# A ViT tower on one NeuronCore: the patch embedding as three single-pass products of high and low parts, with weights standing

**Profile.** How to read it: one execution, slowest core, us unless ns; L and a number is a source line. 1 busy time by engine, 2 the same in 40 slices (tenths; PEclk the granted TensorE clock), 3 DMA queues, 4 the chain that set the end, 5 groups by cost and what they waited for, 6 DMA issues and landing times.

```text
span 1010.1 us, 32976 instructions
## 1 busy us (share of the span) xinstructions
PE 991.9 (98%) x12607; PEld 936.1 (93%) x12607; DVE 713.6 (71%) x2227; ACT 708.6 (70%) x1525; POOL 227.4 (23%) x255
## 2 busy tenths in 40 slices
PE   7999999999999999999999999989999999999998
PEld 5899999999999999999999999987999999999997
DVE  2667666666766666666667777766788888888886
ACT  2666666676666667667667666775788888888885
POOL 3232333323233332223332222351000000000000
PEclk9999999999999999999999999999999999999999
DMA  9844424433441433243313330001011111111111
GB/s 172 127 85 106 85 50 85 88 80 68 88 83 36 85 70 78 50 85 74 78 43 73 81 68 13 13 12 29 17 49 38 44 48 46 33 48 48 41 39 52
DMA packets 120899, 63.36 MB, mean 63 GB/s; under 512 B 97180, under 2 KB 120505, under 8 KB 120761
## 3 DMA queue, kind: packets, MB, share of 16 engines
q1 hardware_dynamic: 120472, 60.98, 29.0%
q10 hardware_dynamic: 288, 0.46, 0.2%
HBM read 48.58 MB, written 12.85 MB: 61 GB/s over the span
## 4 chain that ended last, share of the span: by engine, by line
PE 95%; DVE 1%; ACT 1%; DMA 1%; SPq 1%; issue 0%; POOL 0%; DVEq 0%; ACTq 0%
PE bank L838 13%; PE bank L787 10%; PE bank L789 10%; PE bank L788 10%; PE bank L969 9%; PE bank L825 6%; PE s_ps L898 5%; PE bank L926 5%; PE bank L1094 4%; PE bank L911 4%; PE bank L885 3%; PE s_ps L789 2%; PE s_ps L787 2%; PE s_ps L788 2%; PE bank L886 2%; PE bank L887 2%
## 5 line engine op out<-in xcount | busy, mean ns | idle before, releaser
L730 ACT ACTIVATE g<-bank,b_col 128x392 f32<-128x392 f32 x256 | 150.6, 589 | 56.8 <-PE bank L789 45.7
L525 POOL TENSOR_TENSOR sm<-sm,smax 128x512 f32<-128x512 f32 x98 | 100.3, 1044 | 383.1 <-DVE smax L1212 383.1
L1400 DVE TENSOR_TENSOR g_lo<-g,g_hi 128x392 fp32r<-128x392 f32 x192 | 108.4, 565 | 53.4 <-ACT g_hi L738 50.7
L660 ACT ACTIVATE pT<-bank 128x512 f32<-128x512 f32 x98 | 58.3, 595 | 118.5 <-PE bank L911 118.5
L838 PE MATMUL bank<-twT,xT 128*128 128x128 f32 x1176 | 140.0, 275 | 1.3 <-ACT xT L614 1.3
L838 PEld LDWEIGHTS bank<-twT,xT 128*128 128x128 f32 x1176 | 135.4, 192 | 1.9 <-ACT xT L614 1.5
L638 ACT ACTIVATE qk<-bank 128x512 f32<-128x512 f32 x196 | 113.3, 594 | 12.8 <-PE bank L789 1.5
L532 POOL TENSOR_TENSOR pe_<-pe_,sinv 128x512 f32<-128x512 f32 x98 | 100.4, 1045 | 91.8 <-DVE sinv L1218 91.8
L787 PE MATMUL bank<-zT_hi,qk_hi 128*128 128x256 f32 x392 | 114.7, 293 | 0.9 <-DVE zT_lo L1274 0.9
L789 PE MATMUL bank<-zT_lo,qk_hi 128*128 128x256 f32 x392 | 110.7, 282 | 0.0
L788 PE MATMUL bank<-zT_hi,qk_lo 128*128 128x256 f32 x392 | 110.6, 282 | 0.0
(11 more groups left out here) (160 smaller groups left out, 2357.9 us busy)
## 6 DMA issues: line engine op xcount, KB each, us to landing
xbuf<-in_x SPq DMA_DIRECT2D x78, 448.0 KB, 5.0
h_dram<-h SPq DMA_DIRECT2D x98, 64.0 KB, 2.1
h_in<-h_dram SPq DMA_DIRECT2D x64, 98.0 KB
out<-o_sb SPq DMA_DIRECT2D x64, 98.0 KB
xbuf<-in_x SPq DMA_DIRECT2D x6, 256.0 KB, 6.9
xbuf<-in_x SPq DMA_DIRECT2D x6, 192.0 KB, 6.4
w_raw<-in_L_ffn_W SPq DMA_DIRECT2D x2, 511.5 KB
w_raw<-in_L_ffn_W SPq DMA_DIRECT2D x2, 448.0 KB
```

The source lines that it names most:

```text
L525: pool.tensor_tensor(sm[:, e, :, :], sm[:, e, :, :], smax[:, e, :].unsqueeze(2).to_broadcast([P, HEADS, IMAGES]), ALU.subtract).then_inc(s ...
L730: act.activation(g[:, ring(j, s, halves, 4), :], bank[ring(j, s, halves, 3)][:, 0:PT], ACT.Gelu, bias=b1_col[:, t:t + 1]).then_inc(gelu_do ...
L1400: dve.tensor_tensor(g_lo[:, b, :], g[:, b, :], g_hi[:, b, :].bitcast(F32), ALU.subtract).then_inc(g_ready, 1)
```

**Old kernel.**

| What | Value |
|---|---|
| time of the profiled execution | 1011.91 us |
| span in the profile | 1010.1 us |
| granted TensorE clock, mean | 0.997 |
| TensorE busy, span | 991.9 us (98%) |
| in the stretch 100 to 300 us: TensorE / VectorE / ScalarE / GpSimd busy | 199.84 / 133.81 / 136.73 / 61.42 us |
| in the stretch 680 to 1010 us (end of the loop and experts): the same | 322.97 / 261.40 / 254.67 / 18.98 us |
| chain that ended last: TensorE, VectorE, ScalarE | 95%, 1%, 1% |
| from 60 to 680 us, VectorE waited for the attention output (L1226) | 94.6 us in 46 waits |
| from 60 to 680 us, VectorE waited for the scores (L1205) | 30.3 us in 34 waits |

**Reference program.**

```python
# x: (64, 3, 224, 224) f32, tok_w: (128, 768), 14 x 14 patches of 16 x 16 per image
patches = x.reshape(B, C, 14, 16, 14, 16).transpose(0, 2, 4, 1, 3, 5).reshape(B, 196, 768)
h = einsum('bsk,ek->bse', patches, tok_w) + tok_b          # patch embedding, D = 128
q, k, v = layernorm(h) @ Wq.T, ... @ Wkv.T                 # 8 heads of 64
scores  = einsum('qbhd,kbhd->qkbh', q, k) / 8              # along the 64 images, causal
h = h + (softmax(scores) mixed with v) @ Wo.T
# then a mixture of 6 experts, two of 11 partitions picked per image
out = h + sum_e weight[b, e] * (gelu(layernorm(h) @ W1[e] + b1[e]) @ W2[e] + b2[e])
```

**Change tried.** The turned token weights are held as a high part (ScalarE's copy, rounded to fp32r) and a low part (VectorE's difference). The turned x is held likewise for both tiles of the duo side by side, 256 columns. The embedding is then 18 matmuls, each with 128x128 weights standing and 256 columns of x moving: high by high, low weights by high x, high weights by low x. Its result has the model dimension on the partitions; ScalarE copies it to SBUF, TensorE turns both tiles back behind the first group of keys, and VectorE adds the bias from there. In VectorE's order of a step, the split of the first tile comes first and that of the second tile behind the first reciprocal; the second sum and reciprocal move behind the split of the normalized input, and the packs of the next duo move ahead of the bias in most steps. A few lines of declarations are left out.

```diff
...
         tok_bias = sb("tok_bias", [P, D], at=one)
-        twT = sb("twT", [P, KT, D], at=one)
+        tw_hi = sb("tw_hi", [P, KT, D], F32R, at=one)
+        tw_lo = sb("tw_lo", [P, KT, D], F32R, at=one)
         qk_hi = sb("qk_hi", [P, 2, PAIRS, D], F32R, at=one)
...
         mask = sb("mask", [P, HEADS, IMAGES], at=one)
-        xT = sb("xT", [P, 2, KT, P], at=one)
+        xT_hi = sb("xT_hi", [P, KT, 2, P], F32R, at=one)
+        xT_lo = sb("xT_lo", [P, KT, 2, P], F32R, at=one)
+        hT = sb("hT", [P, 2, P], at=one)
         h0 = sb("h0", [P, HALF_W, D], at=one)
...
         z_ps, z2_ps, t_ps = bank[4], bank[5], bank[6]
+        hb_ps = bank[4][:, 2 * P:4 * P]
         w_ps = [bank[5], bank[6], bank[4]]
...
                 act.wait_ge(prep_pe, i + 1)
-                act.activation(twT[:, 3 * i:3 * i + 3, :], bank[i][:, 0:3 * P].rearrange("p (k e) -> p k e", e=D),
+                act.activation(tw_hi[:, 3 * i:3 * i + 3, :], bank[i][:, 0:3 * P].rearrange("p (k e) -> p k e", e=D),
                                ACT.Copy).then_inc(prep_ev, 1)
...
                 act.wait_ge(xT_ready, m.count(4, 2 * e + h + 1))
-                until(act, proj_ready, m.count(2, e - 1))
-                act.activation(xT[:, e, 3 * h:3 * h + 3, :], xT_ps[e][h][:, 0:3 * P].rearrange("p (k t) -> p k t", t=P),
+                until(act, proj_ready, m.count(1, 0))
+                act.activation(xT_hi[:, 3 * h:3 * h + 3, e, :], xT_ps[e][h][:, 0:3 * P].rearrange("p (k t) -> p k t", t=P),
                                ACT.Copy).then_inc(xT_done, 1)
+
+            def take_h(m):
+
+                act.wait_ge(proj_ready, m.count(1, 1))
+                until(act, hb_ready, m.count(1, 0))
+                act.activation(hT[:, :, :], h_ps[:, :].rearrange("p (e t) -> p e t", t=P), ACT.Copy).then_inc(hT_done, 1)
...
                     take_z2(last)
+                if emb.real():
+                    take_h(emb)
                 if n.real():
...
                 pe.matmul(bank[3][:, :], ident[:, :], mask[:, :, :].rearrange("p h k -> p (h k)"), start=True, stop=True)
-            pe.wait_ge(prep_ev, 2)
+            pe.wait_ge(tw_split, 2)
...
                 pe.wait_ge(attn_w_in, 4 * 16)
+                pe.wait_ge(h0_done, 2)
                 for k, raw in enumerate((wq_raw, wk_raw, wv_raw)):
...
                 if e == 0:
-                    until(pe, xT_done, m.count(4, h - 3))
+                    until(pe, xT_lo_done, m.count(4, h - 3))
                     until(pe, kq_done, m.count(4, h - 7))
...
-            def project(m, e):
-
-                if e == 0:
-                    until(pe, h0_done, m.count(2, 0))
-                    if m.plus(-3).real():
-                        pe.wait_ge(h1_done, m.count(2, -4))
+            def project(m):
+
+
+                until(pe, hT_done, m.count(1, 0))
+                if m.plus(-3).real():
+                    pe.wait_ge(h1_done, m.count(2, -4))
+
+                def product(k, w, xs):
+                    return pe.matmul(h_ps[:, :], w[:, k, :], xs[:, k, :, :].rearrange("p e t -> p (e t)"),
+                                     start=(k == 0 and w is tw_hi and xs is xT_hi), stop=(k == KT - 1 and xs is xT_lo))
+
                 for h in range(HALVES):
-                    pe.wait_ge(xT_done, m.count(4, 2 * e + h + 1))
+                    pe.wait_ge(xT_done, m.count(4, 2 + h + 1))
                     for k in range(h * KT // 2, (h + 1) * KT // 2):
-                        mm = pe.matmul(h_ps[:, e * D:(e + 1) * D], xT[:, e, k, :], twT[:, k, :],
-                                       start=(k == 0), stop=(k == KT - 1))
+                        product(k, tw_hi, xT_hi)
+                for k in range(KT):
+                    product(k, tw_lo, xT_hi)
+                for h in range(HALVES):
+                    pe.wait_ge(xT_lo_done, m.count(4, 2 + h + 1))
+                    for k in range(h * KT // 2, (h + 1) * KT // 2):
+                        mm = product(k, tw_hi, xT_lo)
                 mm.then_inc(proj_ready, 1)
+
+            def turn_h(m):
+
+                pe.wait_ge(hT_done, m.count(1, 1))
+                until(pe, h0_done, m.count(2, 0))
+                for e in range(2):
+                    mm = pe.transpose(hb_ps[:, e * P:(e + 1) * P], hT[:, e, :], ident[:, :])
+                mm.then_inc(hb_ready, 1)
...
                 if n.plus(2).real():
-                    pe.wait_ge(xT_done, n.count(4, a + 9))
+                    pe.wait_ge(xT_lo_done, n.count(4, a + 9))
                 if n.first():
...
                 until(pe, z2T_done, n.count(2, -4))
+                if n.plus(1).real():
+                    pe.wait_ge(h0_done, n.count(2, 4))
                 for e in range(2):
...
                     if m.plus(2).real():
-                        pe.wait_ge(h0_done, m.count(2, 6))
+                        pe.wait_ge(hT_done, m.count(1, 3))
                 for t in range(PAIRS):
...
                 if emb.real():
-                    project(emb, 0)
-                    project(emb, 1)
+                    project(emb)
                 if n.real():
...
                         keys(key, i)
+                        if i == 0 and emb.real():
+                            turn_h(emb)
                 if key.first():
...
                     turn_x(n.plus(3), 0, 1)
+                if emb.real() and not key.real():
+                    turn_h(emb)
             steps(pe, step)
...
+            for i in range(2):
+                w = tw_hi[:, 3 * i:3 * i + 3, :]
+                dve.wait_ge(prep_ev, i + 1)
+                dve.tensor_tensor(tw_lo[:, 3 * i:3 * i + 3, :], bank[i][:, 0:3 * P].rearrange("p (k e) -> p k e", e=D),
+                                  w.bitcast(F32), ALU.subtract).then_inc(tw_split, 1)
+
             def split_weights():
...
                 if e == 0:
-                    dve.wait_ge(proj_ready, m.count(2, 2))
-                dve.tensor_tensor(h0[:, m.tile(e) % HALF_W, :], h_ps[:, e * D:(e + 1) * D], tok_bias[:, :],
+                    dve.wait_ge(hb_ready, m.count(1, 1))
+                dve.tensor_tensor(h0[:, m.tile(e) % HALF_W, :], hb_ps[:, e * D:(e + 1) * D], tok_bias[:, :],
                                   ALU.add).then_inc(h0_done, 1)
+
+            def split_x(m, e):
+
+                until(dve, proj_ready, m.count(1, 0))
+                for h in range(HALVES):
+                    dve.wait_ge(xT_done, m.count(4, 2 * e + h + 1))
+                    k = slice(3 * h, 3 * h + 3)
+                    dve.tensor_tensor(xT_lo[:, k, e, :], xT_ps[e][h][:, 0:3 * P].rearrange("p (k t) -> p k t", t=P),
+                                      xT_hi[:, k, e, :].bitcast(F32), ALU.subtract).then_inc(xT_lo_done, 1)
...
                 closing = n.k == DUOS - 1
+                if emb.real():
+                    split_x(emb, 0)
                 if closing:
...
                     sum_and_invert(n, 0)
-                    sum_and_invert(n, 1)
+                if emb.real():
+                    split_x(emb, 1)
                 if key.first():
...
                                       zT_hi[:, :, :, :].bitcast(F32), ALU.subtract).then_inc(zT_lo_done, 1)
+                if n.real() and not closing:
+                    sum_and_invert(n, 1)
                 if prev.real():
...
                     sum_row(SUMS - 1)
-                if emb.first():
+                pack_early = emb.first() or n.k > 1
+                if n.plus(3).real() and pack_early:
                     for e in range(2):
...
                     mom.then_inc(moments_done, 1)
-                if n.plus(3).real() and not emb.first():
+                if n.plus(3).real() and not pack_early:
                     for e in range(2):
...
```

More of the change, by code:

```diff
@@ L264, in build @@
         xT_ready, xT_done = sem("xT_ready"), sem("xT_done")
-        proj_ready, h0_done = sem("proj_ready"), sem("h0_done")
+        tw_split, xT_lo_done = sem("tw_split"), sem("xT_lo_done")
+        proj_ready, hT_done, hb_ready, h0_done = sem("proj_ready"), sem("hT_done"), sem("hb_ready"), sem("h0_done")
         stats_done = [sem("stats1_done"), sem("stats2_done")]
```

**Effect.** The kernel now needs 4.2% more time.

The changed kernel takes 1054.95 us (median of 4 runs, 1049.02 to 1060.02), where the kernel before took 1011.86 us on the same chip (median of 4, 1009.99 to 1016.13): a ratio of 1.0418, 95% interval 1.0352 to 1.0483. That is 43 us slower, and outside the forecast range. The span of the profiled execution is 1051.7 us.

A forecast was written before the change was run, and what follows sets the result against it. TensorE was taken to set the 13.57 us step: 2.68 - 2.15 - 0.16 - 0.22 = 0.15 us gained per duo, eaten by 0.1 to 0.2 us of waiting; with a longer start, 1013 us, range 1003 to 1028.

The forecast's parts named there:

- a step of the loop stays as long as it was: Loop over duos: TensorE sets the 13.57 us step, and waiting eats its gain; likeliest result 1013 us, start a little longer.
- hardly any slack on the way from attention output to statistics: VectorE between attention output, bias, statistics and next keys: 2 us per step added to 9 of 13.4, hardly any slack left.
- some 2 us were forecast: First steps, where no keys hide the turn back: they cost some 2 us once.
- Packs meeting GpSimd's product: VectorE's packs may now meet GpSimd's second product; no size was given.
- The wait for the second tile's x: TensorE before the embedding: all products need the second tile's x, copied by ScalarE; 0.1 to 0.2 us of waiting per duo.
- TensorE's products and the turn back to places on the partitions: TensorE's embedding: 18 matmuls at 0.12 us take 2.15 us against 2.68 before; turning two tiles back costs 0.22 us.
- slow start: TensorE: the first matmul behind plain f32 turns takes 0.08 us more, at the products and again where the turn back breaks the keys.
- the wait eats what TensorE gains: TensorE per duo: 0.15 us gained, about 7 us over 49 duos, eaten by 0.1 to 0.2 us of waiting.
- The size of VectorE's new work: VectorE's splits: four subtractions of 384 columns, about 0.5 us each, 2 us per step.
- The forecast's way to 1005 us: Second tile's x arrives in time and VectorE keeps up, so the whole 0.15 us per duo stays; 0.34 for faster by over 0.2%.

**Why the prediction was wrong.**

The main cause: the change gives VectorE four subtractions per step, 0.55 us each, and moves four copies of patches (the packs) ahead of the bias, and VectorE then no longer keeps up with TensorE: with both, its way from the attention output to the moments grew from 4.85 to 6.74 us. Without the four subtractions, TensorE's work and VectorE's order kept, the changed kernel took 1020.47 us (1.007 times the kernel before on that chip); with them it takes 1.042 times. The old kernel with its old embedding and VectorE's part alone took 1045.44 us against 1014.48.

- **The step that failed: that a step of the loop stays as long as it was.** The forecast summed TensorE's work and took VectorE's by its share: 9 us of 13.4, plus 2, still fits. It said that VectorE would have hardly any slack on the way from attention output to statistics, and gave that no term. What counts is that way: attention output, sums, splits, bias, moments, ScalarE's inverse root, keys, scores. It grew by 1.89 us. In the old kernel the moments were done 1.06 us before ScalarE took them up, and the last copy of the keys was done 0.39 us before the scores started, now 0.05 us. That was 1.40 us of room in two places; 1.89 us are more, and the step went from 13.57 to 14.13 us. Some 35 such steps are 20 us. In nine late steps VectorE also sums a row (1.08 us), which was hidden before; they went to 14.83 us, 11 us in all, by the other way, through the mask and the copy of x. The scores of the first duo start 2.9 us later, where some 2 us were forecast; about 1.4 us of this go with TensorE's granted clock, which was 0.50 (1.2 GHz) from 28.5 to 31.9 us, after a stretch in which TensorE had been busy 1.40 of 3.50 us. There the products of the keys started 0.21 instead of 0.12 us apart, and 3.20 us passed for work that took 1.78 us at a clock of 1.00 (2.4 GHz) in the kernel without the subtractions. These make 34 of the 42 us between the profiled spans; the rest is mostly single longer steps. Two of them, of 15.99 and 16.51 us, have an idle stretch of TensorE with no releaser in the profile. In both, a 16 KB packet of the DMA queue that the profile's page lists as "instruction" ended 1.3 and 1.6 us before TensorE went on, which points to a wait for program code; no run tests it, and the cause is open.
- **Packs meeting GpSimd's product: named in the forecast, not priced.** Four packs took 1.13 us before, and 1.88 us now that they start while GpSimd multiplies by the inverse sums: one pack of each four takes 1.07 us instead of 0.35. With the packs put back behind the statistics, the changed kernel took 1043.70 us, 1.030 times the kernel before, and no pack took over 0.361 us. In the old kernel the new order alone cost 2 us (1017.19 against 1015.10), and the subtractions with late packs cost 2 us (1017.45); both together cost 31. There neither fills the slack alone, and the two together overfill it.
- **The wait for the second tile's x: right in kind, too small.** Forecast at 0.1 to 0.2 us per step; it was 0.51 us in the changed kernel, and 0.29 us without any subtraction. The first tile's two subtractions delay the mask, and with it GpSimd, the exponents and ScalarE's copy of x. It is not the main cause: without those two the wait that the profile puts down to that copy fell from 20.9 us in all to 1.5 us, and the kernel still took 1041.59 us, 1.028 times the kernel before. Leaving them out won back a third of the loss, about half of that in the steps with a row sum. With the packs late, the chain shows this way at the step of 13.80 us, with the packs on it.
- **TensorE's products and the turn back to places on the partitions: right.** Eighteen products of 256 columns take 2.23 us, where 2.15 and a slow start of 0.08 were forecast. The turn back with its second slow start costs 0.23 us; 0.30 was forecast.
- **That the wait eats what TensorE gains: right.** With no subtraction the step was 13.63 us, against 13.57 for the old embedding. The size of VectorE's new work was right too: 2 us of subtractions per step were forecast, and the two pairs take 1.02 and 0.98 us.
- **The forecast's way to 1005 us** asked that x arrive in time and VectorE keep up. Where VectorE did keep up, x was still 0.29 us late, and the kernel took 1020.47 us.

**What to carry to other kernels.**

Work that is moved to an engine with a third of its time free is priced on the way between the two events that tie it to the pacing engine: take from the trace when its result is ready and when the next engine takes it up, and compare what is added with that gap. Two additions that each fit into the gap can overfill it together, so the gap is filled in once, with all of them, and with the rare steps that carry extra work. An operand built of two tiles starts with the later one: what a kernel hid behind the first tile's work comes into view. Work that is moved off one way can land on another: ask of every place which result waits behind it.

**What the runs showed of the hardware.**

- A copy of 128x384 f32 within SBUF on VectorE took 0.35 us alone and up to 1.075 us when it started 0.19 us into a two-input product of GpSimd (312.98 and 313.17), which itself took 1.04 us; the other three copies of the four kept 0.35 us. That looks like waiting for the other to end rather than sharing. The Trainium skill, "SBUF — State Buffer", section "SBUF: two separate sides", says that the ports shared by VectorE and GpSimd are locked for a whole instruction, and that the one that comes second is blocked; the trace agrees.
- The subtractions of 128x384 elements, one input in PSUM and one in SBUF, took 0.55 us each, where the copies of as many elements within SBUF took 0.35 us. The Trainium skill, "VectorE: DVE Perf Modes", section "The perf-mode tier table (the rule you actually need)", has f32 operations on two tensors, with an operand in PSUM or without, at half the rate of an f32 copy within SBUF; the two durations here agree in direction and differ by a factor of 1.6.
